# Renumbering the rows of the expert sums, and moving row statistics and clearings within a stage

**Profiler page.** One profiled execution on the slowest core, in us unless ns is written; L12 is line 12 of the kernel. 1 busy time (PEld: TensorE's weight loads), 2 busy tenths in 40 slices (PEclk: granted clock), 3 DMA queues, 4 the chain that ended last, 5 costly groups with the idle time before them and its releaser, 6 DMA issues.

```text
span 598.7 us, 13787 instructions
## 1 busy us (share of the span) xinstructions
PE 494.1 (83%) x3952; PEld 420.9 (70%) x3952; DVE 426.9 (71%) x1233; ACT 352.7 (59%) x765; POOL 409.0 (68%) x465
## 2 busy tenths in 40 slices
PE   5788999987788965593998999789999999999800
PEld 4466777764455543472998999688998999999800
DVE  5676778868998974698787776466667766668515
ACT  3486665455887973272676666455666666666500
POOL 5633957674886773376777777388887888888860
PEclk9899999979998986596899999899999999999955
DMA  9999990000000004297799785678887888888679
GB/s 234 328 366 370 371 367 15 1 1 2 1 2 2 1 0 147 79 286 242 239 314 318 244 253 191 176 142 144 144 143 134 157 144 151 146 141 132 71 211 306
DMA packets 94133, 100.47 MB, mean 168 GB/s; under 512 B 15328, under 2 KB 89840, under 8 KB 94064
## 3 DMA queue, kind: packets, MB, share of 16 engines
q1 hardware_dynamic: 72224, 69.04, 38.3%
q0 software_dynamic: 18288, 28.72, 24.5%
q10 hardware_dynamic: 3552, 1.84, 1.1%
HBM read 43.11 MB, written 56.46 MB: 166 GB/s over the span
## 4 chain that ended last, share of the span: by engine, by line
PE 39%; DMA 7%; DVE 5%; issue 5%; ACT 2%; SPq 2%; POOL 1%; ACTq 0%; POOLq 0%; DVEq 0%
DMA sums<-x_tok,ids 6%; PE psA L1588 6%; PE psA L1591 5%; PE psA L1589 5%; PE psT L1567 4%; PE psT L1571 3%; PE psY L1604 3%; PE psY L1605 2%; PE psY L1608 2%; PE psY L1607 2%; PE psY L1606 2%; SPq L1359 2%; DMA w_experts<-sums 1%; PE psDown L1513 1%; POOL sums L1428 1%
## 5 line engine op out<-in xcount | busy, mean ns | idle before, releaser
L1428 POOL DMA_INDIRECT sums<-x_tok,ids x87 | 135.7, 1559 | 29.8 <-issue 17.1
L1402 POOL DMA_INDIRECT slots<-h_rows,slot x96 | 93.9, 978 | 41.0 <-issue 38.6
L1918 DVE TENSOR_TENSOR hp_lo<-psT,hp_hi 128x512 fp32r<-128x512 f32 (+1 forms) x132 | 87.9, 667 | 23.6 <-ACT hp_hi L1694 14.0
L1694 ACT ACTIVATE hp_hi<-psT 128x512 fp32r<-128x512 f32 (+1 forms) x132 | 76.3, 578 | 19.1 <-PE psT L1567 9.5
L1905 DVE SCALAR_TENSOR_TENSOR act<-psA,share,sg 128x128 f32<-128x128 f32 x126 | 44.2, 351 | 60.1 <-ACT sg L1701 59.1
L1588 PE MATMUL psA<-w_experts,hp_lo 128*128 x252 | 83.9, 333 | 3.1 <-DVE hp_lo L1918 1.7
L1591 PE MATMUL psA<-w_experts,hp_hi 128*128 x252 | 82.3, 327 | 0.0
L1589 PE MATMUL psA<-w_experts,hp_hi 128*128 x252 | 82.0, 325 | 0.0
L1701 ACT ACTIVATE sg<-psA 128x176 f32<-128x176 f32 x126 | 39.9, 317 | 62.9 <-PE psA L1591 62.0
L1706 ACT ACTIVATE x_tok<-psY 128x256 f32<-128x256 f32 x126 | 48.4, 384 | 32.1 <-DMA sums<-x_tok,ids 23.1
L1604 PE MATMUL psY<-w_experts,hp_lo 128*128 x126 | 46.4, 369 | 9.6 <-ACT x_tok L1706 5.0
(11 more groups left out here) (263 smaller groups left out, 1401.6 us busy)
## 6 DMA issues: line engine op xcount, KB each, us to landing
x_tok<-slots SPq DMA_DIRECT2D x126, 144.0 KB
slots<-pad_row SPq DMA_DIRECT2D x1, 12528.0 KB, 51.2
slots<-pad_row SPq DMA_DIRECT2D x1, 5616.0 KB, 18.3
w_experts<-sums SPq DMA_DIRECT2D x12, 384.0 KB, 8.4
y_rows<-x_tok SPq DMA_DIRECT2D x29, 128.0 KB, 3.2
sums<-pad_row SPq DMA_DIRECT2D x2, 1664.0 KB, 13.8
d_stage<-in_L_ffn_w_down_dram SPq DMA_DIRECT2D x16, 176.0 KB
wg_nat<-in_L_attn_w_gate_dram SPq DMA_DIRECT2D x1, 2048.0 KB, 16.9
```

The source lines that it names most:

```text
L1402: pool.indirect_dma_start(out=k.slots[q], out_offset=bass.IndirectOffsetOnAxis(ap=slot[:, n, j:j + 1], axis=0), in_=hrow[:, n, :], in_offs ...
L1428: pool.indirect_dma_start(out=k.sums[i % SUMS], out_offset=bass.IndirectOffsetOnAxis(ap=ids[:, i % IDS:i % IDS + 1], axis=0), in_=y[t % YB ...
L1694: nc.scalar.activation(hp_hi[:, p % 2, first:end, :], psT[p % 2][:, first:end, :], ACT.Copy).then_inc(s_hi, 1)
L1918: nc.vector.tensor_tensor(hp_lo[:, p % 2, first:end, :], psT[p % 2][:, first:end, :], hp_hi[:, p % 2, first:end, :].bitcast(F32), ALU.subt ...
```

**Starting point.**

| | us |
|---|---|
| median of 3 runs | 602.88 |
| lowest and highest | 600.68, 603.25 |
| the profiled execution, own time | 600.43 |
| its span, first to last instruction | 598.7 |

**Computes.**

```
x = x + cross_attention(layernorm(x), ctx)          # 16 heads of 16, causal
x = x + bitlinear_mlp(layernorm(x))                 # ternary weights, inner width 1024
x = x + moe(layernorm(x))

def moe(h):                                         # h: [2048, 256]
    scores = softmax(h @ gate_w.T)                  # 16 experts
    topk_w, topk_idx = top_k(scores, 6)
    y = 0
    for e in range(16):                             # expert width 176
        out = silu(h @ w_gate[e].T) * (h @ w_up[e].T) @ w_down[e].T
        y = y + cw[:, e] * out                      # cw: topk_w where e was chosen, else 0
    return y
```

**Patch.** Three things. The rows of sums are numbered by partition first: row p * 12 + n, in the view, in the ids and in the first store, so that the three rows of a chunk lie side by side for each partition. In the first stage DVE aggregates the statistics of 15 tiles ahead of the last down product's residual, and POOL makes their inverse deviations at the end of its list; tile 15 alone is left for the second stage. In the second stage DVE's clearings and gwT_lo move behind the first four rows, and the rows' wait for rstd is left for tile 15 alone.

```diff
@@ -114,6 +114,7 @@
 
 INPUT_PARTS = ((0, 8), (8, 12), (12, NT))
 WEIGHT_PARTS = 4
+MV_EARLY = NT - 1
 EARLY_PAIRS = 7
 
 
@@ -522,11 +523,15 @@
                         input_scales(nc, k, dve, 2)
                     if n + 3 < NT:
                         round_input(n + 3)
+                    if n == NT + 1:
+                        dve.wait_ge(s_rows, NT - 1)
+                        for m in range(MV_EARLY):
+                            nc.vector.bn_aggr(k.mv[:, m, :], k.xstats[:, m, :]).then_inc(k.mv_ready, 1)
                     if n >= 2:
                         hidden_residual(n - 2)
                         statistics(n - 2)
                 dve.wait_ge(s_rows, NT)
-                for n in range(NT):
+                for n in range(MV_EARLY, NT):
                     nc.vector.bn_aggr(k.mv[:, n, :], k.xstats[:, n, :])
 
             @block.gpsimd
@@ -664,6 +669,11 @@
                         input_norms(nc, k, pool, NP - 1)
                     if n in (4, 5):
                         input_gained(nc, k, pool, NT + n - 6)
+                pool.wait_ge(k.mv_ready, MV_EARLY)
+                cols = slice(0, MV_EARLY)
+                nc.gpsimd.tensor_scalar(k.veps[:, cols], k.mv[:, cols, 1], EPS, None, ALU.add).then_inc(k.mv_ready, 1)
+                pool.wait_ge(k.mv_ready, MV_EARLY + 1)
+                nc.gpsimd.tensor_tensor(k.rstd[:, cols], k.veps[:, cols], k.minus_half[:, cols], ALU.pow)
 
             @block.scalar
             def _(act):
@@ -1178,7 +1188,7 @@
 
 def sum_rows(k, a):
 
-    return k.sums[a][0:TB * P, :].rearrange("(n p) d -> p n d", p=P)
+    return k.sums[a][0:TB * P, :].rearrange("(p n) d -> p n d", p=P)
 
 
 def clear_slots(eng, k):
@@ -1215,8 +1225,7 @@
         incl16 = b.sb("incl16", [E, E], BF16)
         iota_e = b.sb("iota_e", [P, E])
         iota_t = b.sb("iota_t", [E, NB])
-        veps = b.sb("r_veps", [P, NT])
-        rstd = b.sb("r_rstd", [P, NT])
+        veps, rstd = k.veps, k.rstd
         gwT_hi, gwT_lo = (b.sb(f"gwT_{p}", [P, DC, E], F32R) for p in ("hi", "lo"))
         lgT = k.gw
         logit = b.sb("logit", [P, NT, E])
@@ -1266,8 +1275,8 @@
         psGU = [psA[:, n, 0:GU] for n in range(2)]
         psOut = psY[:, 0:D]
 
-        (s_gwT, s_gwhi, s_gwlo, s_rstd, s_row, s_T, s_hi, s_lo, s_const) = (b.sem("r_" + n) for n in (
-            "gwT", "gwhi", "gwlo", "rstdd", "row", "T", "hi", "lo", "const"))
+        (s_gwT, s_gwhi, s_gwlo, s_row, s_T, s_hi, s_lo, s_const) = (b.sem("r_" + n) for n in (
+            "gwT", "gwhi", "gwlo", "row", "T", "hi", "lo", "const"))
         pairs_done = NP
         (s_lgT, s_lgTsb, s_lg, s_lgsb, s_ex, s_step, s_counted, s_placed, s_slot, s_table) = (
             b.sem("r_" + n) for n in (
@@ -1375,10 +1384,9 @@
                     step[0] += 1
                     pool.wait_ge(s_const, step[0])
 
-                for cols in (slice(0, TA), slice(TA, NT)):
-                    in_turn(nc.gpsimd.tensor_scalar(veps[:, cols], k.mv[:, cols, 1], EPS, None, ALU.add))
-                    nc.gpsimd.tensor_tensor(rstd[:, cols], veps[:, cols], k.minus_half[:, cols], ALU.pow
-                                            ).then_inc(s_rstd, 1)
+                cols = slice(MV_EARLY, NT)
+                in_turn(nc.gpsimd.tensor_scalar(veps[:, cols], k.mv[:, cols, 1], EPS, None, ALU.add))
+                in_turn(nc.gpsimd.tensor_tensor(rstd[:, cols], veps[:, cols], k.minus_half[:, cols], ALU.pow))
                 in_turn(nc.gpsimd.memset(ustrict[:, :], 1.0))
                 in_turn(nc.gpsimd.affine_select(out=ustrict[:, :], in_=ustrict[:, :], compare_op=ALU.is_ge, fill=0.0,
                                                 base=-1, pattern=[[1, P]], channel_multiplier=-1))
@@ -1394,7 +1402,7 @@
                                        allow_small_or_imprecise_dtypes=True))
                 for first, end in PARTS:
                     in_turn(nc.gpsimd.iota(hrow[:, first:end, ID_COL:ID_COL + 1].bitcast(I32),
-                                           pattern=[[P, end - first], [1, 1]], base=0, channel_multiplier=1))
+                                           pattern=[[1, end - first], [1, 1]], base=0, channel_multiplier=end - first))
 
                 def scatter(q, m):
 
@@ -1748,7 +1756,8 @@
             def _(dve):
                 def row(n):
 
-                    dve.wait_ge(s_rstd, 1 if n < TA else 2)
+                    if n == MV_EARLY:
+                        dve.wait_ge(s_const, 2)
                     nc.vector.tensor_scalar(hrow[:, n, 0:D], k.x[:, n, :], k.mv[:, n, 0:1], rstd[:, n:n + 1],
                                             ALU.subtract, ALU.mult).then_inc(s_row, 1)
 
@@ -1837,6 +1846,16 @@
                     nc.vector.tensor_scalar(woff[:, cols], chosen[0:1, :], float(E - 1), float(WS), ALU.min, ALU.mult
                                             ).then_inc(s_table, 1)
 
+                def cleared():
+                    for r in range(FIRST_RING, RING):
+                        nc.vector.memset(k.gu_stage[r][2 * REM:P, 1, :], 0.0)
+                        nc.vector.memset(k.d_stage[r][:, :, FE:P + 64], 0.0)
+                        nc.vector.memset(k.d_stage[r][:, :, FE + 64:], 0.0)
+                    nc.vector.memset(score[:, :, E:], -1.0)
+                    nc.vector.memset(ones_b[:, :], 1.0)
+                    nc.vector.memset(act_buf[:, :, :], 0.0)
+                    nc.vector.memset(hrow[:, :, ID_COL + 1:], 0.0)
+
                 def pairs(first, end, expert=None):
                     row(2 * first)
                     row(2 * first + 1)
@@ -1844,6 +1863,11 @@
                         if i + 1 < end:
                             row(2 * i + 2)
                             row(2 * i + 3)
+                        if i == 0:
+                            cleared()
+                            dve.wait_ge(s_gwhi, 1)
+                            nc.vector.tensor_tensor(gwT_lo[:, :, :], psGw, gwT_hi[:, :, :].bitcast(F32),
+                                                    ALU.subtract).then_inc(s_gwlo, 1)
                         if i < end:
                             low(i)
                         if i > first:
@@ -1865,17 +1889,6 @@
                     nc.vector.tensor_tensor(d1[64:P, :], psD[64:P, D:2 * D], d1[64:P, :].bitcast(F32), ALU.subtract
                                             ).then_inc(s_dlo, 1)
 
-                for r in range(FIRST_RING, RING):
-                    nc.vector.memset(k.gu_stage[r][2 * REM:P, 1, :], 0.0)
-                    nc.vector.memset(k.d_stage[r][:, :, FE:P + 64], 0.0)
-                    nc.vector.memset(k.d_stage[r][:, :, FE + 64:], 0.0)
-                nc.vector.memset(score[:, :, E:], -1.0)
-                nc.vector.memset(ones_b[:, :], 1.0)
-                nc.vector.memset(act_buf[:, :, :], 0.0)
-                nc.vector.memset(hrow[:, :, ID_COL + 1:], 0.0)
-                dve.wait_ge(s_gwhi, 1)
-                nc.vector.tensor_tensor(gwT_lo[:, :, :], psGw, gwT_hi[:, :, :].bitcast(F32),
-                                        ALU.subtract).then_inc(s_gwlo, 1)
                 split = PARTS[0][1] // 2
                 pairs(0, split)
                 choice(0)
@@ -1988,6 +2001,9 @@
         k.gate_w, k.expert_w = gate_w, (e_gate, e_up, e_down)
         k.mv = b.sb("x_mv", [P, NT, 2])
         k.minus_half = b.sb("minus_half", [P, NT])
+        k.veps = b.sb("r_veps", [P, NT])
+        k.rstd = b.sb("r_rstd", [P, NT])
+        k.mv_ready = b.sem("mv_ready")
         k.x_loaded = [b.sem(f"x_loaded{n}") for n in range(3)]
         k.ctx_loaded = [b.sem(f"ctx_loaded{n}") for n in range(2)]
         k.bit_loaded = [b.sem(f"bit_loaded{n}") for n in range(2)]
```

**Effect.** The edit saved 0.7% of the run time.

| | before | after |
|---|---|---|
| median, us | 601.63 (20 runs) | 598.50 (20 runs) |
| lowest and highest, us | 598.48, 604.14 | 591.50, 601.97 |
| the profiled execution, us | 600.43 | 599.67 |
| its span, us | 598.7 | 597.9 |

The ratio of the times is 0.993, with a 95% interval of 0.9909 to 0.9951: faster by 0.7%, 4.2 us of 601.6, and between 2.9 and 5.5 us. The forecast was 599.7 us, a gain of 3.17 on a median of 602.88 from three runs; twenty runs put that median at 601.63.

The account below looks back on a forecast made before the run. The prediction found no single owner: the last loads bind the end, a single chain the step between stages. Front 0.27 + 1.16 = 1.43, plus loads 1.74, gives 3.17 us off 602.88: 599.7 us, range 596.5 to 602.4.

Parts of the forecast that it names:

- (1) Statistics: Ahead of the barrier: fifteen bn_aggr, 1.10 us, hide in DVE's 2.47 us wait for the last down product.
- (2) The barrier: Between the stages: POOL's power of 15 columns, 2.78 us, ends last, so the barrier comes 0.27 us earlier, not 1.10.
- The bound that I kept: At the barrier: if POOL also goes in as much later as it came out, 0.33 us more is lost.
- (3) Rows first: Behind the barrier: four rows ahead of DVE's clearings and gwT_lo bring the first hp_lo 1.16 us earlier.
- (4) The first store: Store of x into sums[0]: 128 pieces of 12 KB instead of 1536 of 1 KB gain nothing, being hidden.
- (5) The loads: Twelve loads at the end: 3 KB pieces at 400 GB/s take 11.78 us instead of 13.52, gaining 1.74.
- The sentence on the chunk stores: At the end: the chunk stores queue behind the loads and still will; no size given.
- (6) The adds: Scatter-adds into sums: wider steps between successive rows, nothing taken as gain or loss.
- both rivals about adds, slower and faster: Scatter-adds into sums: landing later gives 613 us, chance 0.10; landing earlier regains up to 4.1 us, 595.6, chance 0.08.
- Loads that don't speed up: Rival on the last loads: the memory's rate holds them, not the pieces; 601.1 us, chance 0.23.
- Front eaten: Rival at the barrier: POOL's late power or DVE's clearing leaves 0.3 us of the front's gain; 600.8 us, chance 0.11.

Follow-up runs that it names:

- e9: The whole change run again, unchanged, against the kernel before on the same chip: median 597.57 us, ratio 0.9951.
- e1: Kernel after with the old row numbers and DVE's clearings back ahead of the rows, leaving only the early statistics: 601.12 us, ratio 0.9997 to the kernel before.
- e8: Kernel after, but DVE adds the gathered tile behind the first chunk instead of the last: 598.35 us, ratio 0.9897 to the kernel before.
- e11: e10 with DVE's clearings moved one step further back, behind the second hp_lo: 597.36 us, ratio 0.9955 to the kernel before.
- e4: Kernel before with only the new row numbering: 598.86 us, ratio 0.9974 to the kernel before.
- e6: Kernel after, but POOL makes only 4 columns of the power ahead of the barrier and twelve behind it: 597.17 us, ratio 0.9913 to the kernel before.
- e7: Kernel after, but SP holds the chunk stores until the last load has landed: 599.48 us, ratio 0.9967 to the kernel before.
- e5: Kernel after with the new numbering, but chunks take every fourth row, so pieces are 1 KB again: 602.40 us, ratio 1.0033 to the kernel before.
- e2: Kernel before with only the clearings and gwT_lo moved behind the first four rows: 602.69 us, ratio 1.0027 to the kernel before.
- e3: Kernel after with the old row numbers, so both front parts together: 599.70 us, ratio 0.9984 to the kernel before.
- e10: e6 run again, with POOL's power of 4 columns ahead of the barrier: 597.05 us, ratio 0.9935 to the kernel before.

**Why the prediction was right, point by point.**

The direction, the parts that pay and the size held: a gain of 3.17 forecast, 4.2 (2.9 to 5.5) measured, 2.9 (1.3 to 4.6) in the repeat e9. The two stretches together account for 1.30 + 1.28 = 2.58 us in the first trace and 1.84 + 1.34 = 3.18 in e9. That the forecast comes within 0.04 us of the distance of the medians, 3.13, is luck: in the first trace the barrier's 0.27 and 0.46 of the loads failed to come and the rows brought 0.14 more, and what the time has beyond 2.58 belongs to no step of the prediction.

**(1) Statistics.** The fifteen bn_aggr took 1.10 us beside the wait for the last down product, with 1.34 us left over. As forecast.

**(2) The barrier: 0.27 forecast, 0.00 and 0.54 measured.** POOL's power of 15 columns took 2.77 (forecast 2.78) and ended 0.96 behind the last bn_stats (forecast 230.90 - 229.97 = 0.93). It held the barrier, as the step says. What was mis-sized is what follows: I let DVE start 0.39 behind POOL's last operation, as it had behind its own; it starts 0.63 behind it, and 0.71 in e1, where a clearing comes first. So the first DVE operation of the second stage comes 1.59 behind the last bn_stats in both kernels (231.56 - 229.97, 230.46 - 228.87). The bound that I kept, 0.33 lost if POOL also goes in later, was nearer than the value I took. In e9 the same code gains 0.54, since the wait that covers POOL was longer, and in e8, with a wait of 2.72, it gains 1.06. The term isn't a constant: it hangs on when the last down product comes. The prediction reckoned with one length of that wait, 2.47, of which the bn_aggr leave 1.34; they left 1.34 to 2.72.

**(3) Rows first: 1.16 forecast, 1.30 measured**, in after and in e9 alike: from DVE's first operation to hp_lo 4.18 before (235.74 - 231.56) and 2.88 after (233.34 - 230.46, 231.51 - 228.63). The step's limiter was right, DVE's clearing and not ACT: e11 takes it away and hp_lo waits for ACT's copy.

**(4) The first store** of x into sums landed in 6.9 us, before in 6.7, and nothing waited for it.

**(5) The loads: 1.74 forecast, 1.28 measured**, and 1.26 to 1.59 in e4, e6, e7 and e9 to e11. The rate was forecast at 400 GB/s and is 394; alone that would make 4.72 MB / 349 - 4.72 MB / 394 = 1.54, within this scatter. In the kernel after the first three chunks land 0.60, 0.59 and 0.84 earlier than before, counted from the first issue, and the last 1.28: it builds up, though not evenly. The Trainium skill (DMA: Bandwidth & Descriptors, Where 436 GB/s comes from) bounds a core's HBM transfers near 358 GB/s. The 394 GB/s at a share of 1.03, with one core at work, don't agree with that: the measurement decides, and the rival built on the same rate falls with it. e5 shows the pieces as the cause, for with 1 KB pieces it runs at 354.

The sentence on the chunk stores held: they queue behind the loads. SP's issuing of the twelve loads shrank from 10.90 to 6.27 us, so the first chunk store is issued at 583.09, right behind the first chunk's additions (before at 585.51, 2.4 behind them), and 8.5 us ahead of the last load's landing at 591.6. But its pieces move only from 590 on, as the section on e7 shows.

**(6) The adds: nothing forecast, -0.10 us measured**, 30.5 us idle against 29.8. The earlier trace rows list 4.1 us of waits on earlier adds; the group after lists none among its largest, that of e9 3.1. From the first add to the last the four traces with the old numbering have 176.6 to 177.9 us, the nine with the new one 175.5 to 179.6. So the numbering shows no effect either way, and both rivals about adds, slower and faster, fall.

**The rivals.** Loads that don't speed up: no. Front eaten: POOL came 0.75 behind DVE's last operation (229.83 - 229.08, the rival set 0.83) and in e9 0.20 behind; the barrier's term went, but the rows-first part paid in full.

### Why the profiled executions hide it

From the start of the first product of the experts to that of the copy-out of the 40th block the kernel after took 106.28 us, before 102.40: 3.88 lost there. Gained were 1.10 in the first stage, 2.58 in the two stretches and 0.95 in the steps between: 0.75 is left. Windows of that part, of before, of after and of e9 (granted clock, DMA share, GB/s last):

```profile
322.00:332.00 10.00, 8.45 (x63) 7.87 (x63) 6.97 (x24) 5.73 (x12) 7.66 (x8) 1.00 0.81 272
377.00:387.00 10.00, 8.22 (x44) 7.45 (x45) 4.84 (x20) 4.05 (x14) 3.61 (x4) 0.83 0.62 177
```

```profile
322.00:332.00 10.00, 8.68 (x55) 8.36 (x53) 5.31 (x17) 4.63 (x11) 7.55 (x9) 0.83 0.71 240
377.00:387.00 10.00, 7.46 (x33) 6.87 (x33) 3.13 (x14) 3.57 (x12) 3.06 (x3) 0.66 0.45 136
```

```profile
322.00:332.00 10.00, 8.97 (x65) 8.51 (x66) 6.48 (x22) 5.32 (x13) 7.56 (x9) 1.00 0.77 262
377.00:387.00 10.00, 8.72 (x51) 7.80 (x49) 4.89 (x21) 4.63 (x16) 5.06 (x5) 0.83 0.44 128
```

The trace of after has a granted clock of 0.83 and 0.66 where before has 1.00 and 0.83, a mix of 2.4 and 1.2 GHz: (0.17 + 0.17) x 10 = 3.4 us of full clock less. e9, the same code, has the clock of before in both windows. So this fall is an execution's and not the code's; the traces of e2, e5, e7 and e8 have it some 40 us into the stretch, those of e1, e3, e4, e6 and e9 to e11 don't, and e2 shares the first stage and the numbering of the kernel before. Added up over the whole stretch in windows of 5 us, the clock missing to full speed is worth 3.4 us before, 7.2 after and 4.8 in e9, as an estimate. So in after it accounts for nearly all of the 3.88. e9 took 105.51 us, 3.11 more than before, of which it accounts for 1.4; the rest stays open. e1 to e11 lie between 101.85 and 106.10. In the medians it doesn't eat the gain.

Open as well: that the parts alone (e3 -0.2%, e4 -0.3%) sum to less than the whole's -0.5% and -0.7%; the intervals allow it. In their stretches they do add up: 1.30 of e3 and 1.30 of e4 make 2.60, the whole has 2.58.

**What to carry to other kernels.**

Work moved ahead of a barrier pays only to the point where the engine that took it over becomes the last to arrive, so give that engine no more than the first consumer needs (4 columns in place of 15: the barrier 0 to 1.06 us earlier, by how late the last down product comes), and move what stands between the barrier and that consumer in the same edit, since either half alone gained 0.4 or lost 0.3. Where a final load runs with full DMA engines, look at the size of its contiguous pieces before its bytes: numbering rows so that a chunk is one piece of 3 KB bought 13% of rate with two edited lines. Where single executions scatter by more than a step is worth, measure the step in its own stretch from a fixed point in the trace, and let the timed runs only say that the sum isn't lost.

**What the runs showed of the hardware.**

- When DVE came last to the barrier between the blocks, its first operation behind it started 0.32 us later if that was a normalised row (e6, e8, e10, e11) and 0.39 if it was a clearing (before, e4). When POOL came last, DVE started 0.63 to 0.64 behind POOL's end with a row (after, e3, e5, e7, e9) and 0.71 with a clearing (e1).
- Windows filled with loads from DRAM moved 349 GB/s in pieces of 1 KB (e5 354), 394 in pieces of 3 KB and 408 in pieces of 4 KB, with the DMA engines at a share of 1.09, 1.03 and 1.02. At the end POOL's gathers made 7 to 8% of the bytes.
- SP spent 5.8 to 6.3 us on issuing twelve loads of 384 KB in 3 KB pieces (eight traces), and 10.9 to 12.0 in 1 KB pieces (five traces), so that what SP issues behind them is issued sooner too.
- A chunk store that SP issued at 583.09, while its loads were still flowing, moved its first pieces only after 590.0, when the loads were nearly through.
